# One vision-transformer block on one core: the order of the input loads and of the first TensorE steps

## The edit

The constants go to SyncE's queue, behind the first half of group 1's patches. The positions, the class token and group 2's patches go to ScalarE's queue; the positions come ahead of the second half of group 1's patches, as two loads of 64 rows, and `pos` gets a third plane. GpSimd issues no input load. TensorE projects group 1 directly behind group 0, and turns the class token after group 0's normed tokens. VectorE takes the position bias and the statistics of group 0 first and those of the class token after. The semaphore counts follow, and the turned class token gets another PSUM bank.

```diff
--- before.py
+++ after.py
@@ -65,7 +65,7 @@
         wox = sb("wox", [C + 1, 2, E])
         woT = sb("woT", [C, 2, D + 1])
         wn = sb("wn", [P, D])
-        pos = sb("pos", [P, 2, D])
+        pos = sb("pos", [P, 3, D])
         posbias = sb("posbias", [P, D])
         small = sb("small", [P, P + 4 + HA + HC])
         ident, bqk, mask = small[:, 0:P], small[:, P:P + 4], small[:, P + 4:P + 4 + HA]
@@ -118,7 +118,7 @@
         ps = ctx.enter_context(nc.psum_tensor("ps", [P, 8, 512], fp32))
         embedB = [ps[:, 3:5, 0:D]] + [ps[:, b, 0:2 * D].rearrange("p (t d) -> p t d", t=2) for b in (0, 5, 3)]
         idleB = ps[:, 2, 0:P]
-        clsTB, biasB, meanB, woTB, trB = ps[:, 6], ps[:, 5], ps[:, 6], ps[:, 2], ps[:, 1]
+        clsTB, biasB, meanB, woTB, trB = ps[:, 7], ps[:, 5], ps[:, 6], ps[:, 2], ps[:, 1]
         vclsB, w2B = ps[:, 1], ps[:, 5]
         valB = ps[:, 0, 0:2 * E].rearrange("p (t e) -> p t e", t=2)
         kaB, qaB, qbB = ps[:, 7], ps[:, 5], ps[:, 6]
@@ -241,9 +241,9 @@
             load_first(0)
             load_first(2)
             sp.dma_start(x_sb[:, 0, 0:3], x_in[0, :, 0:3]).then_inc(in_x[1], 16)
+            sp.dma_start(small[:], small_in).then_inc(in_small, 16)
             sp.dma_start(wox[0:C], w_out_in).then_inc(in_wox, 16)
             sp.dma_start(wox[C:C + 1, 1, 0:D], bvo[:, D:2 * D]).then_inc(in_wox, 16)
-            sp.dma_start(x_sb[:, 1], x_in[1]).then_inc(in_x[2], 16)
             sp.dma_start(wvx[0:C, :, 0:D], w_qkv[:, :, 2 * D:3 * D]).then_inc(in_wvx, 16)
             sp.dma_start(wvx[C:C + 1, 1, 0:D], bvo[:, 0:D]).then_inc(in_wvx, 16)
             sp.dma_start(wqk[0:C], w_qkv[:, :, 0:2 * D]).then_inc(in_wqk, 16)
@@ -304,21 +304,16 @@
                 pool.wait_ge(h2_added, (2, 3)[g])
                 tree_path(pool, after, g).then_inc(path_ready, 1)
 
-            pool.dma_start(hx[0:B, TILES, 0:D], cls_tok.to_broadcast([B, D])).then_inc(in_cls, 16)
-            pool.dma_start(small[:], small_in).then_inc(in_small, 16)
-            for h in range(2):
-                pool.dma_start(pos[64 * h:64 * h + 64, 0], posb[0:P:2, h]).then_inc(in_pos, 16)
-            pool.dma_start(pos[:, 1], posb[:, 2]).then_inc(in_pos, 16)
             pool.memset(mhalf[:], -0.5).then_inc(pool_consts, 1)
             pool.memset(qa[:, :, SC:], 0.0).then_inc(pool_consts, 1)
             pool.memset(qb[:, :, SC:], 0.0).then_inc(pool_consts, 1)
             pool.memset(path[:, :, 0:1], 0.0).then_inc(pool_consts, 1)
             pool.memset(gel[:, :, 0:1], 0.0).then_inc(pool_consts, 1)
             pool.wait_ge(pool_consts, 5)
-            root(0, TILES, 1, B)
-            deviation(0, TILES, 1, B)
-            root(1, 0, 2, P)
-            deviation(1, 0, 2, P)
+            root(0, 0, 2, P)
+            deviation(0, 0, 2, P)
+            root(1, TILES, 1, B)
+            deviation(1, TILES, 1, B)
             root(2, 2, 2, P)
             deviation(2, 2, 2, P)
             root(3, 4, 2, P)
@@ -418,13 +413,17 @@
 
             load_first(1)
             load_first(3)
+            sc.dma_start(pos[0:64], posb[0:P:2]).then_inc(in_pos, 16)
+            sc.dma_start(pos[64:P, 1:3], posb[0:P:2, 1:3]).then_inc(in_pos, 16)
             sc.dma_start(x_sb[:, 0, 3:KC], x_in[0, :, 3:KC]).then_inc(in_x1b, 16)
+            sc.dma_start(hx[0:B, TILES, 0:D], cls_tok.to_broadcast([B, D])).then_inc(in_cls, 16)
+            sc.dma_start(x_sb[:, 1], x_in[1]).then_inc(in_x[2], 16)
             clear_values(0)
             clear_values(1)
-            copy_hcT()
             copy_bias()
             copy_woT()
             copy_hT(0)
+            copy_hcT()
             copy_hT(1)
             copy_cls_key()
             copy_keys(0)
@@ -501,7 +500,7 @@
                 spreads((TILES,), mv, ve, ve_ready)
 
             def cls_norm():
-                dve.wait_ge(rstd_ready, 1)
+                dve.wait_ge(rstd_ready, 2)
                 dve.tensor_scalar(hnc[:], hx[0:B, TILES, 0:D], mv[0:B, TILES, 0:1], rstd[0:B, TILES:ALLT], ALU.subtract, ALU.mult).then_inc(hn_ready, 1)
 
             def masks():
@@ -510,8 +509,9 @@
                 dve.tensor_reduce(out=halfof[:], in_=ident[0:B, 0:B].rearrange("p (x c t) -> p c x t", c=2, t=2), axis=AX.XY, op=ALU.add)
 
             def position_bias():
-                dve.wait_ge(in_pos, 48)
-                after(dve.tensor_tensor(posbias[:], pos[:, 0], pos[:, 1], ALU.add))
+                dve.wait_ge(in_pos, 32)
+                dve.tensor_tensor(posbias[0:64], pos[0:64, 0], pos[0:64, 2], ALU.add)
+                after(dve.tensor_tensor(posbias[64:P], pos[64:P, 1], pos[64:P, 2], ALU.add))
 
             def head_masks():
                 after(dve.tensor_reduce(out=headof[:], in_=ident[0:KR, 0:KR].rearrange("p (h k) -> p h k", k=NT), axis=AX.X, op=ALU.add))
@@ -528,7 +528,7 @@
                 spreads((2 * s, 2 * s + 1), mv, ve, ve_ready)
 
             def norm(s):
-                dve.wait_ge(rstd_ready, s + 2)
+                dve.wait_ge(rstd_ready, s + 2 if s else 1)
                 if s >= 2:
                     dve.wait_ge(pe_hT, s - 1)
                 for t in range(2):
@@ -549,7 +549,7 @@
 
             def copy_vcls():
                 dve.wait_ge(pe_vcls, 1)
-                dve.wait_ge(std_ready, 1)
+                dve.wait_ge(std_ready, 2)
                 after(dve.tensor_scalar(vcls[:, 0], vclsB[0:B, 0:C], halfof[:, 0:1], None, ALU.mult))
                 dve.scalar_tensor_tensor(out=vcls[:, 1], in0=vclsB[0:B, C:D], scalar=halfof[:, 1:2], in1=vcls[:, 0], op0=ALU.mult, op1=ALU.add)
                 dve.tensor_scalar(hx[0:B, TILES, D:E], vclsB[0:B, D:E], std[0:B, TILES:ALLT], None, ALU.mult).then_inc(vcls_copied, 1)
@@ -561,7 +561,7 @@
                 dve.tensor_copy(v_sb[:, s % 2], valB[:, :, 0:D].rearrange("p t (c w) -> p c t w", c=2)).then_inc(v_copied, 1)
 
             def scale_own_logits(s):
-                dve.wait_ge(std_ready, s + 2)
+                dve.wait_ge(std_ready, s + 2 if s else 1)
                 T = slice(2 * s, 2 * s + 2)
                 dve.tensor_tensor(hx[:, T, D:E], valB[:, :, D:E], std[:, T].unsqueeze(2).to_broadcast([P, 2, NODES]), ALU.mult).then_inc(lg_ready, 1)
 
@@ -652,13 +652,13 @@
             dve.memset(h2x[B:P, TILES, D:E], 0.0).then_inc(consts_set, 1)
             dve.memset(meanw[:], 1.0 / D).then_inc(consts_set, 1)
             dve.wait_ge(consts_set, CONSTS)
+            position_bias()
+            add_pos(0)
+            statistics(0)
             cls_statistics()
             masks()
-            position_bias()
+            norm(0)
             cls_norm()
-            add_pos(0)
-            statistics(0)
-            norm(0)
             add_pos(1)
             statistics(1)
             head_masks()
@@ -758,13 +758,13 @@
                 last.then_inc(pe_h, 1)
 
             def turn_cls():
-                pe.wait_ge(in_small, 16)
-                pe.wait_ge(hn_ready, 1)
+                pe.wait_ge(hn_ready, 2)
                 for c in range(2):
                     last = pe.transpose(clsTB[0:C, c * B:(c + 1) * B], hnc[:, c * C:(c + 1) * C], ident[0:B, 0:B])
                 last.then_inc(pe_hcT, 1)
 
             def turn_biases():
+                pe.wait_ge(in_small, 16)
                 for j, (a, n) in enumerate(((0, P), (P, P), (2 * P, D - P), (P + D, D - P))):
                     last = pe.matmul(biasB[C:C + 1, a:a + n], bqk[0:n, j:j + 1], ident[0:n, 0:n], start=True, stop=True)
                 last.then_inc(pe_bias, 1)
@@ -772,7 +772,6 @@
             def mean_win():
                 pe.wait_ge(in_wox, 32)
                 pe.wait_ge(consts_set, CONSTS)
-                pe.wait_ge(hcT_copied, 1)
                 for c in range(2):
                     last = pe.matmul(meanB[0:C, 0:NODES], meanw[:], wox[0:C, c, D:E], start=(c == 0), stop=(c == 1))
                 last.then_inc(pe_mean, 1)
@@ -797,13 +796,13 @@
             def cls_values():
                 pe.wait_ge(in_wvx, 32)
                 pe.wait_ge(winc_ready, 1)
-                pe.wait_ge(hT_copied, 1)
+                pe.wait_ge(hcT_copied, 1)
                 for c in range(2):
                     last = pe.matmul(vclsB[0:B, 0:E], hnT[0:C + c, c, CLS:CLS + B], wvx[0:C + c, c], start=(c == 0), stop=(c == 1))
                 last.then_inc(pe_vcls, 1)
 
             def turn_hn(s):
-                pe.wait_ge(hn_ready, s + 2)
+                pe.wait_ge(hn_ready, s + 2 if s else 1)
                 if s >= 2:
                     pe.wait_ge(hT_copied, s)
                 for c in range(2):
@@ -953,12 +952,12 @@
             pe.wait_ge(idle_set, 1)
             idle_matmuls(WARM)
             project_first()
-            turn_cls()
+            project_patches(1)
             turn_biases()
-            project_patches(1)
             mean_win()
             turn_wout()
             turn_hn(0)
+            turn_cls()
             project_patches(2)
             cls_values()
             values(0)
```

## What the kernel has to compute

```python
def reference(x, cls_tok, W, b, pos_emb, w_qkv, b_qkv, w_out, b_out, w_in, w_node):
    h = einsum('bnd,de->bne', patchify(x), W) + b + pos_emb        # 64 x 16 x 192, from 768
    h = concatenate([broadcast(cls_tok), h], axis=1)               # 64 x 17 x 192
    q, k, v = split_heads(layernorm(h) @ w_qkv.T + b_qkv)          # 12 heads of 16
    h = h + (softmax(q * 16 ** -0.5 @ k.T + 1.0) @ v) @ w_out.T + b_out
    logits = layernorm(h) @ w_in.T                                 # 21 nodes
    # ten steps: idx = min(2 * idx + 1 + (logits[idx] > 0), 20), from idx = 0
    # coeff[n]: the sum over the steps at node n of gelu(logit of the step)
    return h + coeff @ w_node
```

## Where the time went without the edit

| what | before |
| --- | --- |
| median of three runs | 88.11 us |
| the profiled execution's own time | 87.86 us |
| its span in the trace | 85.7 us |
| TensorE matmul busy | 73.9 us (86%) |
| VectorE busy | 49.0 us (57%) |
| ScalarE busy | 35.3 us (41%) |
| GpSimd busy | 18.0 us (21%) |
| chain that ended last, by engine | PE 72%, DMA 9%, DVE 9% |
| chain, largest lines | PE L757 16%, PE L828 13%, DMA pos<-posb 9% |

### One profiled run, no edit

The page is one execution under the profiler, slowest core; times in us unless marked ns, Lnnn a source line. Parts: engine busy times, 40 slices in busy tenths (PEclk is TensorE's granted clock), DMA queues, the critical chain, the costliest instruction groups (busy, mean ns, idle before and its releaser), DMA issues.

```text
span 85.7 us, 2454 instructions
## 1 busy us (share of the span) xinstructions
PE 73.9 (86%) x999; PEld 63.5 (74%) x999; DVE 49.0 (57%) x145; ACT 35.3 (41%) x80; POOL 18.0 (21%) x53
## 2 busy tenths in 40 slices
PE   5977619999999999999999999999999999943900
PEld 5957418999979899988987779877988888522400
DVE  4602155108147942559768665795386876998430
ACT  0999103004000094190693293455849545023000
POOL 4900304001200240300000000000002851760650
PEclk9999998589999999999999999999999999999555
DMA  2999999800000235102354000214454000000364
GB/s 25 328 307 336 317 335 257 305 12 8 0 0 11 92 36 50 16 6 99 31 48 107 4 8 0 99 18 50 36 48 50 1 0 8 0 0 0 90 177 123
DMA packets 16878, 7.37 MB, mean 86 GB/s; under 512 B 13826, under 2 KB 15956, under 8 KB 16868
## 3 DMA queue, kind: packets, MB, share of 16 engines
q1 hardware_dynamic: 15780, 5.33, 27.3%
q10 hardware_dynamic: 752, 1.28, 4.3%
q0 software_dynamic: 336, 0.62, 3.2%
HBM read 5.57 MB, written 1.65 MB: 84 GB/s over the span
## 4 chain that ended last, share of the span: by engine, by line
PE 72%; DMA 9%; DVE 9%; POOL 3%; issue 2%; POOLq 1%; ACT 0%; DVEq 0%
PE ps L757 16%; PE ps L828 13%; DMA pos<-posb 9%; PE ps L891 8%; PE ps L822 7%; PE ps L862 6%; PE ps L911 5%; PE ps L875 5%; PE ps L906 4%; PE ps L950 3%; PE ps L811 2%; DVE stats L487 2%; POOL pos L310 1%; PE ps L802 1%; PE ps L769 1%
## 5 line engine op out<-in xcount | busy, mean ns | idle before, releaser
L757 PE MATMUL ps<-first,x_sb 128*128 128x192 f32 x72 | 14.0, 358 | 0.0
L757 PEld LDWEIGHTS ps<-first,x_sb 128*128 128x128 f32 x72 | 13.3, 217 | 0.1
L828 PE MATMUL ps<-hnT,wqk 96*128 96x256 f32 (+3 forms) x48 | 11.5, 382 | 0.0
L828 PEld LDWEIGHTS ps<-hnT,wqk 96*128 96x128 f32 (+1 forms) x48 | 8.7, 189 | 1.4 <-issue 0.3
L377 ACT ACTIVATE kdb<-ps,small 64x256 f32<-64x256 f32 x16 | 6.2, 465 | 7.9 <-PE ps L828 7.9
L287 POOL TENSOR_TENSOR rstd<-ve,mhalf 128x2 f32<-128x2 f32 (+1 forms) x4 | 3.0, 744 | 28.3 <-DVE ve L496 28.3
L278 POOL TENSOR_TENSOR rstd<-ve,mhalf 128x2 f32<-128x2 f32 (+1 forms) x5 | 3.4, 675 | 26.2 <-DVE ve L496 26.2
L523 DVE TENSOR_TENSOR hx<-ps,posbias 128x384 f32<-128x384 f32 x4 | 2.2, 554 | 9.4 <-PE ps L757 9.4
L891 PE MATMUL ps<-vd,pT 102*32 102x102 f32 x256 | 7.4, 254 | 0.0
L911 PE MATMUL ps<-wox,oT 96*128 96x213 f32 (+1 forms) x32 | 6.8, 349 | 0.0
L891 PEld LDWEIGHTS ps<-vd,pT 102*32 102x32 f32 x256 | 5.5, 109 | 1.6 <-issue 1.2
(11 more groups left out here) (118 smaller groups left out, 128.4 us busy)
## 6 DMA issues: line engine op xcount, KB each, us to landing
x_sb<-x_in SPq DMA_DIRECT2D x2, 768.0 KB, 11.9
v_scratch<-v_sb SPq DMA_DIRECT2D x4, 192.0 KB, 2.0
vd<-v_scratch SPq DMA_DIRECT2D x24, 32.0 KB, 2.7
first<-first_in ACTq DMA_DIRECT2D x1, 448.0 KB, 6.8
first<-first_in SPq DMA_DIRECT2D x1, 448.0 KB, 5.8
x_sb<-x_in SPq DMA_DIRECT2D x1, 384.0 KB, 8.8
x_sb<-x_in ACTq DMA_DIRECT2D x1, 384.0 KB, 9.6
wqk<-w_qkv SPq DMA_DIRECT2D x1, 288.0 KB, 11.2
```

Of the source, the lines that this page charges most:

```text
L757: last = pe.matmul(embedB[s][:, t], patches[s][:, k, t:TOK:2], wtok[:, k], start=(k == 0), stop=(k == KC - 1))
L828: last = pe.matmul(dst[:, 0:n], wqk[0:C + c, c, col * P:(col + 1) * P], hnT[0:C + c, c, tokens(s):tokens(s) + n], start=(c == 0), stop=(c ...
```

## On the chip

Run time went down by 3.9%.

The changed kernel takes 84.26 us (median of 12 executions, 83.70 to 85.17) against 87.96 us before (12 beside it, 87.07 to 89.88): 3.7 us less, ratio 0.9614, 95% interval 0.9573 to 0.9656. The profiled execution took 84.27 us; its span fell from 85.7 to 82.2 us.

What follows compares the result with a forecast made beforehand. TensorE was taken to bound the kernel; group 2 starting at 16.8 us against 20.43 us gains 3.6 us, about half from idling and class-token work, half from the clock: 84.6 us, range 83.6 to 86.2.

Steps and rivals of the forecast that it cites:

- Bound by TensorE: From the first matmul behind the class token until past 70 us: TensorE work done earlier in the first 20 us comes off the end.
- the head start of group 2: Start of group 2's projection: 16.8 us against 20.43 us, a gain of 3.6 us.
- The clock: Group 1's projection: granted clock 0.50 around 15 us follows the idle stretch, 5.79 against 3.91 us; about half the gain.
- Group 1's second half: Patches on ScalarE's queue behind 245 KB of positions, GpSimd's 313 KB no longer competing: landing left at about 11.0 us.
- group 2's patches were put at about 16 us: Group 2's patches, on ScalarE's queue behind 1.3 MB, should land at about 16 us.
- the latest landing for a normed group 0: Positions must land by 10.5 us or so for group 0's norm to be ready at 15.6 us; expected to hold.
- 3 of the 24 matmuls: Group 1's projection: three steps before the second half lands, other 21 at 0.163 us each, 3.4 us; end at 14.4 us.
- The way to no gain: Loads bring group 1's second half at 12.5 us, group 2's at 18 us; clock drops for 3.4 us; time 87.2 us.

## Review

### Why the prediction was right

**The cause.** TensorE's order is the main cause. The kernel before turned the class token before it projected group 1; the token's norm stood behind a position load that landed at 11.5 us, while group 1's patches had landed by 10.4 and 11.3 us. With the one line moved so that group 1 is projected first, all loads as before, the kernel took 85.17 us, against 87.78 us for the kernel before beside it: 2.6 of the 3.7 us that the whole change brought. Another way to close the gap was not tried: VectorE could take the token's norm ahead of the position bias, as the token's root was ready at 9.4 us.

**Bound by TensorE.** It was said that what TensorE does earlier in the first 20 us comes off the end. It held for the most part: the start of group 2's projection moved from 20.43 to 16.32 us, 4.1 us, the third group's residual by 3.8 us, the span by 3.5 us, the median by 3.7 us. Of the 0.6 us lost between the first and the span, 0.2 us are in group 2's projection itself (4.11 against 3.91 us), some 0.2 us in a new wait (attention's matmuls wait for the values that come back from memory, a wait that the list of before doesn't have), and some 0.3 us at the end, where the half clock comes earlier in the work of the last tree matmuls. The prediction had none of the three. It put the head start of group 2 at 3.6 us, 0.5 us too low, and let all of it reach the end; the two errors nearly cancel, and so far the closeness of 84.6 us to the measured 84.26 us is luck.

**The clock.** It was said that the half clock, 0.50 around 15 us, follows the idle stretch, and that about half the gain would come from it. The link is shown twice. With the 2.6 us gap of the kernel before filled by matmuls on zeros, the clock stayed at 1.00 and group 1's projection took 4.17 us in place of 5.86 us. With a gap of 3.45 us put back into the changed kernel it took 5.76 us, and 4.07 us with that gap filled. The Trainium skill, "TensorE: Matmul & The Clock Gate", Part 1, says that the array is throttled by default and activity releases it; these traces agree, with 0.50 behind an idle stretch and 1.00 behind a filled one. In time the clock is worth 1.2 us by the median when the kernel before has its gap filled (87.78 to 86.58 us), and 1.4 us in the changed kernel with the gap put back (88.58 against 87.19 us); in the traces group 1's projection is 1.7 us shorter in both. With the kernel before filled, 0.35 us of that did not show in the traced execution, because its positions landed later and the token's turn with them. So the clock gave 1.2 of the 3.7 us by the medians and 1.7 of the 4.1 us in the traces, a third to two fifths of the gain, where half, 1.8 us, was said; this was the mis-sized share of the sum.

Not every execution seems to lose its clock: of 13 of the kernel before, ten took 87.64 to 89.31 us at a mean granted clock of 0.923 to 0.941, and three 86.26 to 86.89 us at 0.951 to 0.954. That the difference between them is this fall is inferred from the mean clock, as no trace shows a quick execution of this kernel. The size fits: in the traced one the clock stood at 0.50 for some 3.4 us (14.3 to 17.7 us), which takes an estimated 0.02 off the mean of an 85.7 us span.

**The landings.** Group 1's second half was put at 11.0 us and landed by 10.8 us; group 2's patches were put at about 16 us and landed near 13.7 us (issued at 4.09 us, 9.6 us to landing). The positions were in by 9.2 us, when VectorE formed the bias, well before the 10.5 us that were named as the latest landing for a normed group 0 at 15.6 us. That limit was too strict: in this trace the normed group 0 was ready 4.0 us behind the start of the bias, so positions at 10.5 us would have given an estimated 14.5 us, not 15.6 us. TensorE idled for 0.37 us in front of group 1's last 18 matmuls, and group 1 ended at 13.99 us where 14.4 us were predicted. The prediction let 3 of the 24 matmuls run ahead of the second half and priced 21 behind it at 3.4 us. In the profile each of those steps is two matmuls, so 6 ran ahead and 18 behind, in 3.20 us. Group 1's second half landed 0.5 us earlier than before (11.3 to 10.8 us), although 240 KB of positions stood ahead of it on its queue (the prediction's 245 KB are the same in thousands of bytes). Of the first weights and patches too, 448 KB took 5.9 us on ScalarE's queue where they took 6.8 us with GpSimd loading beside it. "DMA: Bandwidth & Descriptors" of the Trainium skill, in "Queues, rings and completion order", has each DMA engine take turns between the queue rows that have work; the quicker landings of patches and weights agree with one row fewer, but the class token and the constants, moved behind large loads, took longer (7.8 us each in place of 6.6 and 7.1 us), and no run took GpSimd's loads away without adding others.

**The loads by themselves** were no gain, which the prediction didn't ask. With only the loads moved, the kernel took 90.19 us, 2.4 us more than before: the class token lands later, TensorE waits 3.9 us for its norm in place of 2.6 us, and the half clock follows as before. With TensorE's order moved as well they took 84.75 us, and TensorE still waited 0.8 us for group 0's norm, since VectorE waited for the token first. The whole change, with the token last on VectorE too, took 84.26 us. How much of the last 0.9 us (85.17 to 84.26 us) belongs to the loads and how much to VectorE's order is not settled. In the traced executions some 0.5 us of it is a wait of attention's matmuls for values from memory, 0.7 us with TensorE's order alone and 0.2 us with the whole change; why it differs isn't shown.

**The way to no gain** that was named (both landings late, the clock still low, 87.2 us) had no part: both landed earlier than assumed.

### What to carry to other kernels

In a list of steps that an engine runs in fixed order, look at what each idle stretch waits for, and ask whether a later step already has its data: moving one such step forward gave 2.6 us here without touching a load. Price an idle stretch of TensorE at its length and at what its clock loses behind it; filling it with idle matmuls shows the second part by itself (1.7 us in the traces here, behind gaps of 2.6 and 3.45 us). A load moved back on a queue has to be paired with moving back every step that waits for it, on each engine: half of such a change can be slower than none.

### What the runs showed that was not expected

An idle stretch doesn't seem to cost the clock in every execution. The changed kernel with an empty gap of 3.45 us took 86.79 us in its quickest execution and 89.32 us in its slowest; with the gap filled, 86.63 to 88.01 us. The stretch makes the time spread as well as grow, so a single execution on each side can hide or double the effect. The Trainium skill, "TensorE: Matmul & The Clock Gate", Part 1, says that the point at which the full clock sets in under sustained matmuls varies from run to run; whether the same lies behind the spread here, no run shows.

Moving a load without its users cost more than expected by the median: 90.19 us where at most 89.4 us were expected. The traced execution, with a gap of 3.9 us, took 89.35 us and is no surprise. Two of the four took 90.77 and 91.58 us at a mean clock of 0.916 and 0.918, and no trace shows where they lost it, so the cause of the excess stays open.
